# Who loads and splits the rows of x in the front stage of a sparse attention layer

## Chip, cores and metric

The kernel runs on one core of one Trainium2 chip. Its metric is the device time of one execution in microseconds, the median of several runs; lower is better. One execution of it was also taken by the hardware profiler, and all rows below are from that execution.

## What is computed

One layer of a graph transformer over 4096 nodes with 512 features: projections to q, k and v, attention of 8 heads in which each node sees only the nodes that an adjacency matrix of 4096 x 4096 integers allows (and itself), an output projection, and a feed-forward block with two layer norms.

```python
mask = adj.astype(jnp.float32) + jnp.eye(n, dtype=jnp.float32)
q = (h @ Wq.T + bq).reshape(n, N_HEADS, D_K)
k = (h @ Wk.T + bk).reshape(n, N_HEADS, D_K)
v = (h @ Wv.T + bv).reshape(n, N_HEADS, D_K)
scores = jnp.einsum('nhd,mhd->hnm', q, k) / jnp.sqrt(jnp.float32(D_K))
scores = jnp.where(mask[None, :, :] == 0, jnp.float32(-1000000000.0), scores)
attn = jax.nn.softmax(scores, axis=-1)
ctx = jnp.einsum('hnm,mhd->nhd', attn, v).reshape(n, D_MODEL)
attn_out = ctx @ Wo.T + bo
h1 = _layer_norm(h + attn_out, ln1_g, ln1_b)
ff = jax.nn.relu(h1 @ W1.T + b1) @ W2.T + b2
h2 = _layer_norm(h1 + ff, ln2_g, ln2_b)
```

## The kernel before

Three stages follow one another: `project_and_list`, `attend` and `feed_forward`. Each is a block of five instruction streams (one for each engine and one for SyncE, which only issues DMAs), and a stage begins when every stream of the one before has ended. The change is in the first stage alone.

**The first stage does two things side by side.** TensorE projects the rows of x in 8 groups (g = 0 to 7) of 512 rows. VectorE scans the adjacency matrix in 64 tiles (t = 0 to 63) of 64 query rows, packs each into bits, and lists which keys any query of a tile sees.

*Projection.* For exactness every float is split into a high part (`x_high`, a copy into the matmul's shorter format) and a low part (`x_low`, the difference of the two), and each product is three passes: high by high, low by high, high by low. A group is 12 chunks of 12 matmuls: 4 for q, then 4 pairs of k and v. ScalarE takes each chunk out of PSUM (2 buffers for q, 4 for k and v), writes q at the end of the fourth chunk (`q_tab`, 1 MB) and k and v at the end of the group (`kv_tab`, 2 MB), both by its own DMA queue. The buffers of x alternate (`g % 2`), so the rows of group g can be loaded when group g - 2 has been multiplied. The high part of group g + 1 is made by ScalarE in the middle of group g, between the last q chunk and the first k chunk, and ScalarE waits there for the load. TensorE waits at the start of a group for `x_low_done`.

*Scan.* SyncE loads the tiles (1 MB each) into 4 buffers, a new one when VectorE is done with the old (`flag_done`). VectorE adds the diagonal (`add_own`), and packs (`pack`, its first and longest instruction makes bytes of 0 and 1 from the integers). After each 8 tiles come `marks(n)` (which keys are seen, and a count, L490 to L498) and, 7 tiles later, `starts(n - 1)` (the place of each in the list, L505 to L515), for which TensorE adds up the counts in two small matmuls (L289, L290). They stand at chunk 10(n+1)+4 of TensorE's order, chunk 83 for the last. TensorE waits there for `cnt_done`.

*List.* GpSimd writes the places found into `cell_tab` in HBM by indirect DMAs of its own, 8 for each group of 8 tiles (`scatter`, L251), once `starts` has signalled `placed`. In the kernel before, GpSimd's stream holds, beside these, the loads of the rows of x for groups 2 to 7 (`load`, L257) and the low parts of these groups (`split`, L263). The scatters of groups 4 and 5 both stand ahead of the load of group 7.

*End of the stage.* When the scan is done, TensorE interleaves with the last group six pieces (`items`, L299 and L301, at chunks 86 to 93) that say which tile an item belongs to. When the last of them and all 64 scatters are done, the list is read back and VectorE decodes it (`decode`, from L574), SyncE writes it out (L228), and the attention begins with its first load (L741).

Of the kernel before, what the change touches and what calls it, by code (L numbers as in the profile page):

```python
# [5 lines left out]
F32 = mybir.dt.float32  # L6
# [6 lines left out]
ALU = mybir.AluOpType  # L13
# [3 lines left out]
P = 128  # L17
# [16 lines left out]
G = 512  # L34
NG = N // G
TG = G // P
# [36 lines left out]
def wait_alone(engine, passed, *waits):  # L73

    for semaphore, value in waits:
        engine.wait_ge(semaphore, value)
        engine.sem_inc(passed, 1)


def project_and_list(nc, a, q_tab, kv_tab, cell_tab, rec_tab, it_tile, it_reset, it_last, rounds, early, zero):  # L80
# [10 lines left out]
    with ExitStack() as ctx:  # L91
# [76 lines left out]
        kv_sum, kv_done = sem("kv_sum"), sem("kv_done")  # L168
        bias_done = sem("bias_done")
        w_high_done, w_low_done = sem("w_high_done"), sem("w_low_done")  # L170
        x_first = [sem(f"x_first_{b}") for b in range(2)]
        x_high_done, x_low_done = sem("x_high_done"), sem("x_low_done")
        adj_in = [sem(f"adj_in_{b}") for b in range(ADJ)]
        own_in = sem("own_in")
# [12 lines left out]
        passed = sem("passed")  # L187
        block = ctx.enter_context(nc.Block())
        CONSTS = ("own", "below", "ident", "dump", "weight", "cell", "iota_item")
        TILES = [(n, min(n + BANK, IMAX)) for n in range(0, IMAX, BANK)]  # L190

        CHUNKS = 3 * CD
        SUMS = {10 * (n + 1) + (4 if n + 1 < NG else 3): n for n in range(NG)}
# [41 lines left out]
        @block.gpsimd  # L235
        def _(pool):
            pool.dma_start(own_half[:, :, :], a["own_half"].rearrange("p (t h) -> p t h", h=2)).then_inc(own_in, 16)
            pool.dma_start(bq[:, :], a["bq"]).then_inc(b_in, 16)
            for row in (0, 32):
                pool.dma_start(bk[row:row + 1, :], a["bk"].rearrange("(a o) -> a o", a=1)).then_inc(b_in, 16)  # L240
            pool.memset(q[1][:, :, :, :], 0.0).then_inc(zeroed, 1)
            for b in range(2):
                for c in range(HP):
                    at = D + c * VW + DK
                    pool.memset(kv[b][:, :, at:at + 1], 1.0).then_inc(zeroed, 1)
            pool.wait_ge(zeros_out, 16 * 4)

            def scatter(n):
                wait_alone(pool, passed, (placed, n + 1))
                for t in range(n * TQ, (n + 1) * TQ):  # L250
                    pool.indirect_dma_start(out=cell_tab, out_offset=bass.IndirectOffsetOnAxis(ap=index[:, t:t + 1].bitcast(U32), axis=0),  # L251
                                            in_=word[:, t, :], in_offset=None).then_inc(scattered, 16)

            def load(g):

                wait_alone(pool, passed, (kv_sum, (g - 1) * 2 * TG))
                pool.dma_start(x[g % 2][:, :, :], a["xT"][:, g * G:(g + 1) * G].rearrange("(c p) n -> p c n", p=P))\  # L257
                    .then_inc(x_in[g % 2], 16)

            def split(g):  # L260
                b = g % 2
                wait_alone(pool, passed, (x_high_done, g + 1))
                pool.tensor_tensor(x_low[b][:, :, :], x[b][:, :, :], x_high[b][:, :, :].bitcast(F32), ALU.subtract)\  # L263
                    .then_inc(x_low_done, 1)

            for g in range(2, NG):
                load(g)
                split(g)
                if g < NG - 1:
                    scatter(g - 2)  # L270
                if g == NG - 2:
                    scatter(g - 1)
            for n in range(NG - 2, NG):
                scatter(n)
            pool.wait_ge(scattered, 16 * T)

# [73 lines left out]
        def _(act):  # L350
            def load(g):
                act.dma_start(x[g % 2][:, :, :], a["xT"][:, g * G:(g + 1) * G].rearrange("(c p) n -> p c n", p=P))\
                    .then_inc(x_first[g], 16)

            load(0)
            load(1)
# [1 line left out]
                act.dma_start(dst[:, :], a[name]).then_inc(c_in, 16)  # L358

            def split(g):  # L360
                if g < 2:
                    act.wait_ge(x_first[g], 16)
                else:
                    act.wait_ge(x_in[g % 2], g // 2 * 16)
                act.activation(x_high[g % 2][:, :, :], x[g % 2][:, :, :], ACT.Copy).then_inc(x_high_done, 1)

            split(0)
# [21 lines left out]
            def group(g):  # L389
                b = g % 2  # L390
                if g >= 2:
                    act.wait_ge(q_out[b], g // 2 * 16)
                if g == 1:
                    act.wait_ge(zeros_out, 16 * 4)
                for c in range(CD):
                    evicted(g * CHUNKS + c)
                    act.wait_ge(q_sum, g * CD + c + 1)
                    act.activation(q[b][:, :, c, :], q_ps[:, c % 2, :].rearrange("p (t q) -> p t q", q=QT),
                                   ACT.Identity, bias=bq[:, c:c + 1]).then_inc(q_done, 1)
                act.wait_ge(q_done, (g + 1) * CD)  # L400
                act.dma_start(q_tab[g * TQ * P:(g + 1) * TQ * P, :].rearrange("(t p) f -> p t f", p=P),
                              q[b][:, :, :, :].rearrange("p t c q -> p t (c q)")).then_inc(q_out[b], 16)
                if g and g + 1 < NG:
                    split(g + 1)
                if g >= 2:
                    act.wait_ge(kv_out[b], g // 2 * 16)
                for t in range(TG):
                    at = g * 2 * TG + 2 * t
                    evicted(g * CHUNKS + CD + 2 * t)
                    act.wait_ge(kv_sum, at + 1)  # L410
                    act.activation(kv[b][:, t, 0:D], kv_ps[:, at % 4, :], ACT.Copy).then_inc(kv_done, 1)
                    evicted(g * CHUNKS + CD + 2 * t + 1)
                    act.wait_ge(kv_sum, at + 2)
                    both = kv[b][:, t, D:KVW].rearrange("p (c v) -> p c v", v=VW)
                    heads = kv_ps[:, (at + 1) % 4, :].rearrange("p (c j d) -> p c j d", j=2, d=DK)
                    act.activation(both[:, :, 0:DK], heads[:, :, 0, :], ACT.Copy)
                    act.activation(both[:, :, DK + 1:VW], heads[:, :, 1, :], ACT.Copy).then_inc(kv_done, 1)
                act.wait_ge(kv_done, (g + 1) * 2 * TG)
                act.dma_start(kv_tab[g * G:(g + 1) * G, 0:KVW].rearrange("(t p) f -> p t f", p=P), kv[b][:, :, :]).then_inc(kv_out[b], 16)

            for g in range(NG):
# [14 lines left out]
        def _(dve):  # L436
# [15 lines left out]
            dve.tensor_copy(pick[32:33, :], ones[32:33, :]).then_inc(bias_done, 1)  # L452
            def split(g):

                dve.wait_ge(x_high_done, g + 1)
                dve.tensor_tensor(x_low[g][:, :, :], x[g][:, :, :], x_high[g][:, :, :].bitcast(F32), ALU.subtract)\
                   .then_inc(x_low_done, 1)

            split(0)
# [67 lines left out]
            for n in range(NG):  # L527
                for i in range(TQ):
                    t = n * TQ + i
                    if t >= 2:  # L530
                        add_own(t)
                        pack(t)
                    if n and i == TQ - 2:
                        starts(n - 1)
                marks(n)
# [984 lines left out]
```

## Time and profile before

| what | value |
|---|---|
| median of 3 runs | 2050.8 us (2048.36 to 2056.31) |
| profiled execution, its own time | 2054.98 us |
| its span in the trace | 2053.2 us |
| TensorE busy over the span | 1893.9 us (92%) |
| VectorE busy | 1312.5 us (64%) |
| ScalarE busy | 955.8 us (47%) |
| GpSimd busy | 491.5 us (24%) |
| DMA, mean rate | 164 GB/s |
| first stage ends at about | 377 us |

Engines are PE (TensorE's matmuls), PEld (its weight loads), DVE (VectorE), ACT (ScalarE), POOL (GpSimd) and SP (SyncE). A q behind a name (ACTq) is that engine's sequencer, which issues DMAs. Busy shares are means over stages with different limits, so the rows below are from the first stage.

### The profile page before, as it was taken

Reading aid. Unit: us, or ns where it says so; the run is one execution under the profiler, and the core shown is the slowest. Engines: PE = TensorE matmul, PEld = TensorE weight load, DVE = VectorE, ACT = ScalarE, POOL = GpSimd, SP = SyncE. Lnnn points to the kernel's source line nnn. Section 1 sums busy time; section 2 is a strip of 40 time slices with the busy share of each in tenths; the row PEclk is TensorE's granted clock in tenths of the full one; section 3 lists DMA queues with packets and bytes.
Section 4 is the critical chain, followed back from the end, with each engine's and each line's share of the span. In section 5 each row is a group of like instructions: output and inputs, shape, how many; then the busy total and the mean of one; then the engine's idle time right before and its main releaser. Section 6 shows DMA issues by size and latency. Waiting matters only on the chain. (4 is left out here: it accounts for less than half of the span.)

```text
span 2053.2 us, 53820 instructions
## 1 busy us (share of the span) xinstructions
PE 1893.9 (92%) x17562; PEld 1575.3 (77%) x17562; DVE 1312.5 (64%) x3147; ACT 955.8 (47%) x2209; POOL 491.5 (24%) x594
## 2 busy tenths in 40 slices
PE   6999985299999999999999579999999999999997
PEld 5777753177777777777778468888888888888886
DVE  6889965467777777777777565555555555555553
ACT  3222213267777777777778553232232233322222
POOL 0335550244444444444444200000000000000000
PEclk9999998699999999999999879999999999999999
DMA  9999985598887798877777210000000000000000
GB/s 366 373 360 378 362 223 179 202 320 270 268 270 241 237 292 264 265 242 238 233 217 224 59 31 29 30 31 28 28 31 31 31 28 23 31 31 31 31 10 21
DMA packets 176722, 336.57 MB, mean 164 GB/s; under 512 B 52979, under 2 KB 115827, under 8 KB 167968
## 3 DMA queue, kind: packets, MB, share of 16 engines
q0 software_dynamic: 51904, 152.23, 23.3%
q1 hardware_dynamic: 108240, 148.78, 21.6%
q10 hardware_dynamic: 16528, 34.92, 5.1%
q8 instruction: 27, 0.44, 0.1%
q14 instruction: 23, 0.19, 0.0%
HBM read 327.67 MB, written 60.10 MB: 189 GB/s over the span
## 5 line engine op out<-in xcount | busy, mean ns | idle before, releaser
L790 POOL DMA_INDIRECT kv<-kv_tab,att_rec x334 | 336.4, 1007 | 331.9 <-PE att_o_ps L883 139.8
L1191 PE MATMUL ff_hid_ps<-ff_hT,ff_high 128*128 128x256 f32 x2048 | 371.7, 283 | 1.7 <-DVE ff_hT L1340 1.7
L1269 ACT ACTIVATE it_tile<-ff_hid_ps,ff_b 128x256 f32<-128x256 f32 x256 | 107.4, 471 | 477.5 <-PE ff_hid_ps L1191 477.5
L1191 PEld LDWEIGHTS ff_hid_ps<-ff_hT,ff_high 128*128 128x128 f32 x2048 | 321.5, 190 | 9.5 <-DVE ff_hT L1340 2.1
L1207 PE MATMUL ff_w_ps<-ff_high,ff_hid 128*128 128x512 f32 x1024 | 323.2, 396 | 0.0
L911 ACT ACTIVATE att_kT<-att_tr_ps 128x512 f32<-128x512 f32 x330 | 200.6, 608 | 206.9 <-PE att_tr_ps L836 206.9
L1191 PE MATMUL ff_hid_ps<-ff_hT,rest_w1T 128*128 128x256 f32 x1024 | 288.7, 282 | 0.0
L836 PE MATMUL att_tr_ps<-att_ident,kv 128*128 128x128 f32 x1320 | 215.4, 286 | 69.6 <-DMA kv<-kv_tab,att_rec 66.0
L1388 DVE TENSOR_TENSOR ff_hid<-it_tile,ff_hid 128x512 fp32r<-128x512 f32 x128 | 88.6, 692 | 287.1 <-ACT ff_hid L1272 281.9
L924 ACT ACTIVATE att_s<-att_s_ps,att_negm 128x256 f32<-128x256 f32 x652 | 259.1, 509 | 0.0
L988 DVE TENSOR_REDUCE att_gmax<-att_s_ps 128x4 f32<-128x1024 f32 x164 | 200.6, 1223 | 67.3 <-ACT att_s L924 49.2
L836 PEld LDWEIGHTS att_tr_ps<-att_ident,kv 128*128 128x128 f32 x1320 | 139.4, 142 | 98.9 <-DMA kv<-kv_tab,att_rec 53.4
L883 PEld LDWEIGHTS att_o_ps<-kv,att_pT 128*64 128x64 f32 x5184 | 165.0, 138 | 62.7 <-issue 62.7
L1207 PEld LDWEIGHTS ff_w_ps<-ff_high,ff_hid 128*128 128x128 f32 x1024 | 184.6, 188 | 36.4
L1207 PE MATMUL ff_w_ps<-rest_w2T,ff_hid 128*128 128x512 f32 x512 | 202.3, 395 | 0.0
L1191 PEld LDWEIGHTS ff_hid_ps<-ff_hT,rest_w1T 128*128 128x128 f32 x1024 | 194.3, 190 | 0.0
L883 PE MATMUL att_o_ps<-kv,att_pT 128*64 128x65 f32 x5184 | 187.5, 225 | 0.0
L858 PE MATMUL att_s_ps<-att_kT,att_qT 64*64 64x256 f32 x2624 | 181.2, 392 | 0.0
L932 ACT ACTIVATE att_pT<-att_pT_ps 128x512 f32<-128x512 f32 x324 | 175.3, 599 | 0.0
L869 PE MATMUL att_pT_ps<-att_ident,att_s 128*128 128x128 f32 x1296 | 168.2, 273 | 0.2
L869 PEld LDWEIGHTS att_pT_ps<-att_ident,att_s 128*128 128x128 f32 x1296 | 146.5, 141 | 0.6 <-ACT att_s L924 0.6
L858 PEld LDWEIGHTS att_s_ps<-att_kT,att_qT 64*64 64x64 f32 x2624 | 84.9, 133 | 55.7 <-issue 35.4
(202 smaller groups left out, 2626.8 us busy)
## 6 DMA issues: line engine op xcount, KB each, us to landing
qkv_adj<-in_adj_tab SPq DMA_DIRECT2D x64, 1024.0 KB, 11.2
att_qT<-q_tab SPq DMA_DIRECT2D x165, 128.0 KB
ctx_items<-att_orun SPq DMA_DIRECT2D x162, 130.0 KB
kv_tab<-qkv_kv ACTq DMA_DIRECT2D x8, 2056.0 KB, 21.6
ff_cx<-ctx_items SPq DMA_DIRECT2D x64, 130.0 KB, 2.7
q_tab<-qkv_q ACTq DMA_DIRECT2D x8, 1024.0 KB, 22.5
it_reset<-in_x SPq DMA_DIRECT2D x16, 512.0 KB, 3.3
out_rows<-ff_h SPq DMA_DIRECT2D x16, 512.0 KB, 2.8
```

What stands on the lines that cost most here:

```text
L790: return pool.indirect_dma_start(out=out, out_offset=None, in_=src, in_offset=bass.IndirectOffsetOnAxis(ap=index.bitcast(U32), axis=0), ** ...
L836: mm = pe.transpose(tr_ps[:, n * P:(n + 1) * P], kv[it.b][:, c, at:at + P], ident[:, :])
L858: mm = pe.matmul(s_ps[to, r, j, u * KEYS:(u + 1) * KEYS], qT[it.b % R3][of, c, :], kT[r][of, c, :], start=False, stop=True, tile_position= ...
L869: mm = pe.transpose(pT_ps[:, j, n * P:(n + 1) * P], s[it.b % R2][:, m, c * P:(c + 1) * P], ident[:, :])
L883: mm = pe.matmul(values_of(j * HB + u)[to, :], pT[:, j, u * CK + c, to], kv[it.b][:, c, at:at + DK + 1], start=c == 0, stop=c == CK - 1, t ...
L911: act.activation(kT[it.b % R2][:, u * HB:(u + 1) * HB, :].rearrange("p c k -> p (c k)"), tr_ps[:, :], ACT.Copy)\
L924: ins = act.activation(s[it.b % R2][:, m, :], s_ps[:, it.b % R2, j, u * KEYS:(u + 1) * KEYS], ACT.Exp, bias=negm[it.b][:, m:m + 1], scale= ...
L932: act.activation(pT[:, j, :, :].rearrange("p c q -> p (c q)"), pT_ps[:, j, :], ACT.Copy).then_inc(pT_read, 1)
L988: dve.tensor_reduce(gmax[it.b][:, :], s_ps[:, it.b % R2, :, :].rearrange("p j (u k) -> p (j u) k", k=KEYS), AX.X, ALU.max)\
L1191: mm = pe.matmul(hid_ps[:, n % 2, j * RF:(j + 1) * RF], part(1, k)[:, i, f * P:(f + 1) * P], hT[l][:, i, :], start=(i, l, k) == todo[0], s ...
L1207: mm = pe.matmul(w2_ps[:, t, :], hid[l][:, n % RING, j * RF + t * P:j * RF + (t + 1) * P], part(2, k)[:, n * FB + j, :], start=start, stop ...
L1269: ins = act.activation(raw[n % 2][:, cols], hid_ps[:, n % 2, cols], ACT.Relu, bias=b1[:, f:f + 1])
```

## The change

ScalarE issues the loads of groups 2 to 7: at the end of group g it issues the load of group g + 2, just ahead of the write of `kv_tab`, on the same queue. VectorE makes the low parts of all groups; those of groups 2 to 7 stand in the scan ahead of tiles 18, 27, 36, 45, 54 and 63. GpSimd's stream has only the scatters, each behind its own wait for `placed`. The separate semaphores of the first two loads go.

```diff
+        SPLITS = {9 * g: g for g in range(2, NG)}
...
-            def load(g):
-
-                wait_alone(pool, passed, (kv_sum, (g - 1) * 2 * TG))
-                pool.dma_start(x[g % 2][:, :, :], a["xT"][:, g * G:(g + 1) * G].rearrange("(c p) n -> p c n", p=P))\
-                    .then_inc(x_in[g % 2], 16)
-
-            def split(g):
-                b = g % 2
-                wait_alone(pool, passed, (x_high_done, g + 1))
-                pool.tensor_tensor(x_low[b][:, :, :], x[b][:, :, :], x_high[b][:, :, :].bitcast(F32), ALU.subtract)\
-                    .then_inc(x_low_done, 1)
-
-            for g in range(2, NG):
-                load(g)
-                split(g)
-                if g < NG - 1:
-                    scatter(g - 2)
-                if g == NG - 2:
-                    scatter(g - 1)
-            for n in range(NG - 2, NG):
+            for n in range(NG):
                 scatter(n)
...
             def split(g):
-                if g < 2:
-                    act.wait_ge(x_first[g], 16)
-                else:
-                    act.wait_ge(x_in[g % 2], g // 2 * 16)
+                act.wait_ge(x_in[g % 2], g // 2 * 16 + 16)
                 act.activation(x_high[g % 2][:, :, :], x[g % 2][:, :, :], ACT.Copy).then_inc(x_high_done, 1)
...
                 act.wait_ge(kv_done, (g + 1) * 2 * TG)
+
+                if g + 2 < NG:
+                    load(g + 2)
                 act.dma_start(kv_tab[g * G:(g + 1) * G, 0:KVW].rearrange("(t p) f -> p t f", p=P), kv[b][:, :, :]).then_inc(kv_out[b], 16)
...
             def split(g):
 
+                b = g % 2
                 dve.wait_ge(x_high_done, g + 1)
-                dve.tensor_tensor(x_low[g][:, :, :], x[g][:, :, :], x_high[g][:, :, :].bitcast(F32), ALU.subtract)\
+                dve.tensor_tensor(x_low[b][:, :, :], x[b][:, :, :], x_high[b][:, :, :].bitcast(F32), ALU.subtract)\
                    .then_inc(x_low_done, 1)
...
             for n in range(NG):
                 for i in range(TQ):
                     t = n * TQ + i
+                    if t in SPLITS:
+                        split(SPLITS[t])
                     if t >= 2:
                         add_own(t)
                         pack(t)
```

GpSimd's order in the kernel before, from the load of group 5 to the end of the stage (`qkv_x` are rows of x, `cell_tab<-qkv_word,qkv_index` is a scatter of one tile):

```order
L257 DMA qkv_x<-in_xT 128x4x512
L263 TENSOR_TENSOR qkv_x_low<-qkv_x,qkv_x_high 128x2048
L251 DMA cell_tab<-qkv_word,qkv_index 303616x2 x8
L257 DMA qkv_x<-in_xT 128x4x512
L263 TENSOR_TENSOR qkv_x_low<-qkv_x,qkv_x_high 128x2048
L251 DMA cell_tab<-qkv_word,qkv_index 303616x2 x16
L257 DMA qkv_x<-in_xT 128x4x512
L263 TENSOR_TENSOR qkv_x_low<-qkv_x,qkv_x_high 128x2048
L251 DMA cell_tab<-qkv_word,qkv_index 303616x2 x16
```

And GpSimd's order now, from its last memset to the end of the stage, in one row:

```order
L246 MEMSET qkv_kv 128x4 x8
L252 DMA cell_tab<-qkv_word,qkv_index 303616x2 x64
```

Loads and low parts are gone from this stream; nothing stands between two scatters but the wait for `placed`.

ScalarE at the end of group 0 and into group 1, before (L411 to L417 take k and v out, L398 takes q out, L365 makes the high part of group 2):

```order
L411 ACTIVATE qkv_kv<-qkv_kv_ps 128x512
L416 ACTIVATE qkv_kv<-qkv_kv_ps 128x4x64
L417 ACTIVATE qkv_kv<-qkv_kv_ps 128x4x64
L419 DMA kv_tab<-qkv_kv 128x4x1028
L398 ACTIVATE qkv_q<-qkv_q_ps,qkv_bq 128x8x64 x4
L401 DMA q_tab<-qkv_q 128x8x256
L365 ACTIVATE qkv_x_high<-qkv_x 128x2048
```

The same place now:

```order
L390 ACTIVATE qkv_kv<-qkv_kv_ps 128x512
L395 ACTIVATE qkv_kv<-qkv_kv_ps 128x4x64
L396 ACTIVATE qkv_kv<-qkv_kv_ps 128x4x64
L334 DMA qkv_x<-in_xT 128x4x512
L401 DMA kv_tab<-qkv_kv 128x4x1028
L377 ACTIVATE qkv_q<-qkv_q_ps,qkv_bq 128x8x64 x4
L380 DMA q_tab<-qkv_q 128x8x256
L344 ACTIVATE qkv_x_high<-qkv_x 128x2048
```

One DMA issue (L334) has come in ahead of the write of k and v; the rest stands as before.

VectorE at tile 18, before, from the packing of tile 17 on (numbers at the rows' start are places in its stream, and L471 is the diagonal, L477 the bytes, L481 the bits):

```order
142 L477 TENSOR_SCALAR qkv_flag_1<-qkv_adj 128x2048
143 L481 SCALAR_TENSOR_TENSOR qkv_flag_1<-qkv_flag_1 128x32x8
144 L481 SCALAR_TENSOR_TENSOR qkv_flag_1<-qkv_flag_1 128x32x4
145 L481 SCALAR_TENSOR_TENSOR qkv_bits<-qkv_flag_1 128x32x2
146 L471 TENSOR_SCALAR qkv_adj<-qkv_adj,qkv_own_half 128x32
```

The same place now, with the waits of each:

```order
142 L460 TENSOR_SCALAR qkv_flag_1<-qkv_adj 128x2048 [waits qkv_own_done]
146 L439 TENSOR_TENSOR qkv_x_low_0<-qkv_x_0,qkv_x_high_0 128x2048 [waits qkv_x_high_done,qkv_bits_done]
147 L454 TENSOR_SCALAR qkv_adj<-qkv_adj,qkv_own_half 128x32 [waits qkv_adj_in_2]
```

The low part of group 2 (row 146, L439) now stands between tiles 17 and 18, and waits for the high part.

## Rows read from the trace of the kernel before

**Rows 1.** The head of the page.
```profile
span 2053.2 us, 53820 instructions
```

**Rows 2.** Timeline of SP (start us, us, what): list read back, first load of attention.
```profile
319.10 0.37 SPq L222 DMA_DIRECT2D qkv_adj<-cell_tab  x1
...
377.41 0.34 SPq L741 DMA_DIRECT2D att_rec<-rec_tab  x1
```

**Rows 3.** Timeline of VectorE: tile 63, its count and place, start of decoding; [idle before].
```profile
286.23 0.41 DVE L471 TENSOR_SCALAR qkv_adj<-qkv_adj,qkv_own_half 128x32 int32<-128x32 int32 x2
...
290.31 0.42 DVE L493 TENSOR_REDUCE qkv_cnt<-qkv_found 128x8 f32<-128x256 f32 x1
...
294.29 0.17 DVE L515 TENSOR_TENSOR qkv_index<-qkv_place,qkv_dump 128x8 int32<-128x8 f32 x1
...
329.07 0.59 DVE L574 SCALAR_TENSOR_TENSOR qkv_adj<-qkv_adj,qkv_iota_item 128x416 f32<-128x416 f32 x1 [30.62 <-issue]
```

**Rows 4.** Timeline of TensorE: group 2 begins, group 6 resumes, last of `items`.
```profile
92.04 1.18 PE L327 MATMUL qkv_q_ps<-qkv_x_high,qkv_w_high_q 128*128 128x512 f32 x4
...
279.38 2.07 PE L341 MATMUL qkv_kv_ps<-qkv_w_high_k,qkv_x_high 128*128 128x512 f32 x4 [9.60 <-ACT qkv_kv L411]
...
327.55 0.37 PE L301 MATMUL qkv_l_ps<-qkv_adj,qkv_minus 63*128 63x14 f32 x2
```

**Rows 5.** Timeline of ScalarE: ends of groups (`kv_tab`), high parts of groups 3, 7.
```profile
56.75 0.38 ACTq L419 DMA_DIRECT2D kv_tab<-qkv_kv  x1
...
92.57 0.37 ACTq L419 DMA_DIRECT2D kv_tab<-qkv_kv  x1
...
115.55 1.91 ACT L365 ACTIVATE qkv_x_high<-qkv_x 128x2048 fp32r<-128x2048 f32 x1 [11.61 <-DMA qkv_x<-in_xT]
...
245.50 0.37 ACTq L419 DMA_DIRECT2D kv_tab<-qkv_kv  x1
...
276.94 1.91 ACT L365 ACTIVATE qkv_x_high<-qkv_x 128x2048 fp32r<-128x2048 f32 x1 [18.64 <-DMA qkv_x<-in_xT]
...
295.08 0.37 ACTq L419 DMA_DIRECT2D kv_tab<-qkv_kv  x1
```

**Rows 6.** Waits of TensorE from 92.5 to 296 us: total, times, longest.
```profile
PE qkv_kv_ps L341 <- ACT qkv_kv L411: 12.2, 2, 9.6
PE qkv_l_ps L289 <- DVEq L494: 4.8, 4, 2.0
```

**Rows 7.** Timeline of GpSimd: load and low part of group 7, last scatter.
```profile
261.34 0.80 POOL L257 DMA_DIRECT2D qkv_x<-in_xT  x1
279.03 4.55 POOL L263 TENSOR_TENSOR qkv_x_low<-qkv_x,qkv_x_high 128x2048 fp32r<-128x2048 f32 x1 [16.89 <-ACT qkv_x_high L365]
...
307.31 0.97 POOL L251 DMA_INDIRECT cell_tab<-qkv_word,qkv_index  x1 [0.30 <-issue]
```

**Rows 8.** Timeline of VectorE in the scan: tiles 13, 18 and 62.
```profile
74.17 3.65 DVE L471 TENSOR_SCALAR qkv_adj<-qkv_adj,qkv_own_half 128x32 int32<-128x32 int32 x2 [1.61 <-DMA qkv_adj<-in_adj_tab]
...
96.52 0.45 DVE L471 TENSOR_SCALAR qkv_adj<-qkv_adj,qkv_own_half 128x32 int32<-128x32 int32 x2
...
278.64 5.10 DVE L481 SCALAR_TENSOR_TENSOR qkv_flag<-qkv_flag 128x256 int32<-128x256 int32 x2
```

**Rows 9.** Groups by line and form, 0 to 460 us: low parts on both engines.
```profile
L263 POOL TENSOR_TENSOR qkv_x_low<-qkv_x,qkv_x_high 128x2048 fp32r<-128x2048 f32 x6 | 28.2, 4693 | 102.3 <-ACT qkv_x_high L365 102.3
...
L456 DVE TENSOR_TENSOR qkv_x_low<-qkv_x,qkv_x_high 128x2048 fp32r<-128x2048 f32 x2 | 4.6, 2292 | 6.7 <-ACT qkv_x_high L365 6.7
```

**Rows 10.** Windows: busy us of each engine, PEclk, DMA share, GB/s.
```profile
24.00:280.00 256.00, 238.68 (x992) 183.83 (x993) 216.06 (x486) 59.96 (x110) 98.99 (x60) 0.97 0.98 367
```

**Rows 11.** DMA issues, 0 to 330 us: KB each, median us to landing.
```profile
q_tab<-qkv_q ACTq DMA_DIRECT2D x8, 1024.0 KB, 22.5
qkv_x<-in_xT POOLq DMA_DIRECT2D x6, 1024.0 KB, 15.9
...
qkv_x<-in_xT ACTq DMA_DIRECT2D x2, 1024.0 KB, 12.1
```

More of the change, by code:

```diff
@@ L170, in project_and_list @@
         w_high_done, w_low_done = sem("w_high_done"), sem("w_low_done")
-        x_first = [sem(f"x_first_{b}") for b in range(2)]
         x_high_done, x_low_done = sem("x_high_done"), sem("x_low_done")
@@ L352, in load @@
                 act.dma_start(x[g % 2][:, :, :], a["xT"][:, g * G:(g + 1) * G].rearrange("(c p) n -> p c n", p=P))\
-                    .then_inc(x_first[g], 16)
+                    .then_inc(x_in[g % 2], 16)
             load(0)
```

## The prediction

> **What bounds the kernel now.** I read the page's head first: a span of 2053.2 us [rows 1]. The three stages follow one another, so what matters for this change is when the first one ends. SyncE's timeline gives that: the attention's first load is issued at 377.41 [rows 2]. I then went backward. VectorE's timeline shows decoding begin at 329.07, after it had sat idle for 30.62 us [rows 3]; from there to 377.41 it is a fixed run of 48.3 us that the change does not touch. Two things have to be there for it: the list read back, whose load SyncE issues at 319.10 when the last scatter has landed [rows 2], and the last piece of `items`, which TensorE begins at 327.55 [rows 4]. TensorE is the later one by some 5 us (the read back needs about 3 us more), so **TensorE's projection sets the end of this stage**. The piece stands near the end of group 7, and group 6 ended at 295.08 by ScalarE's timeline [rows 5]: decoding begins 34.0 us after that, all of it TensorE at work. So the question is what the change does to the time 295.08.
>
> A group with no waits takes 92.57 - 56.75 = 35.8 us [rows 5]. The five groups 2 to 6 took 295.08 - 92.57 = 202.5 us, where 5 x 35.8 is 179.1: 23.4 us were lost. The waits of TensorE in that stretch name 17.0 of them: 12.2 on ScalarE's emptying of k and v, of which 9.6 at one place, and 4.8 on VectorE's counts [rows 6]. The other 6.4 are mostly slower matmuls after such a wait: four of them took 2.07 us at 279.38 against 1.18 at 92.04 [rows 4], which is the lower of the two clock levels (1.2 for 2.4 GHz), in a stretch whose granted clock is 0.97 of full speed on the mean [rows 10].
>
> The 9.6 us have a clear history. Group 5 ended at 245.50, from when its buffer was free for group 7 [rows 5]. GpSimd issued that load at 261.34, since 16 scatters stood ahead of it [rows 7]. It landed 15.6 us later, ScalarE stood at the high part until 276.94 [rows 5], took nothing out of PSUM meanwhile, and TensorE ran out of buffers.
>
> VectorE has a loss of its own. GpSimd's low part of group 7 ran from 279.03 to 283.58 [rows 7], and two instructions of VectorE that overlap it took 5.10 us and ended 0.16 us after it [rows 8]. VectorE does not slow down there, it stands. At tile 13 the same shows: 3.65 us for a pair that takes 0.45 at tile 18 [rows 8]. The six low parts took 4.69 us each on GpSimd, and one takes 2.29 on VectorE [rows 9].
>
> **The change, part by part.** *Loads on ScalarE.* An issue costs ScalarE about 0.4 us, as its neighbour for `kv_tab` does, and ScalarE has idle time in every group, so the issues are free. The load of group 7 starts at the end of group 5 and no longer 15.8 us later. How late may a load be? The one of group 3 landed at 115.55, and TensorE then waited 12.2 - 9.6 = 2.6 us [rows 5, 6]; counted from the end of group 1 at 92.57, a landing within 115.55 - 92.57 - 2.6 = 20.4 us costs TensorE nothing. How long will it take on ScalarE's queue? The trace has only the first two loads there, 12.1 us; on GpSimd's queue a load took 15.9; and the q writes, the slowest on ScalarE's queue, took 22.5 [rows 11]. I take 16, nearest to the same transfer in the same stretch, which costs nothing; the far end, 22.5, would cost 2.1 us in each of five groups, 10.5. So the 12.2 us of waits on ScalarE go.
>
> *Low parts on VectorE.* The low part of group 2 stands ahead of tile 18. VectorE began that tile at 96.52 [rows 8]. Without the stop at tile 13 (3.65 - 0.45 = 3.2) it would be there at 93.3, and end the low part at 95.6. TensorE wants it at 92.04 [rows 4]. That is **a new wait of 3.6 us**, on which all projection is queued. From there the clean pace would end group 6 at 92.57 + 3.6 + 179.1 = 275.3.
>
> Next the scan. From tile 18 to the rows at 278.64 in tile 62 VectorE took 182.1 us [rows 8]. In it lie four low parts of GpSimd (groups 3 to 6), each a stop of some 4.4 us, 17.6 in all; four of its own at 2.3, 9.2, come in. That leaves 173.7 us, and from 95.6 it reaches the same place at 269.3, ends the tile about 2 us later, and has the low part of group 7 at about 273.6, 1.7 us ahead of TensorE's need. Tile 63 to its count takes from 286.23 to 290.73, 4.5 us [rows 3], so the count is there at about 278.1. TensorE wants it at chunk 83, one chunk (about 3.7 us with its emptying) ahead of the end of group 6: at 271.6. So **the count of the last tiles is late next**, and by it group 6 ends at 278.1 + 3.7, near 282.
>
> That takes all of VectorE's waits for tiles as they were. Part of them should go. The DMA engines were 98% busy from 24 to 280 us and moved 367 GB/s [rows 10], 94.0 MB. The same bytes at the full share, 374 GB/s, would take 251 us and be done at 275; about 3 MB of these are writes that the scan does not need, 8 us of traffic. So tile 63 can land between 267 and 275, and cannot be much earlier than VectorE asks for it. I take 3 us off for this, and put 2 us on for the lower clock after a long wait (279.38 in rows 4). Group 6 then ends at 281.
>
> *Scatters.* They no longer wait behind anything. The place of tile 63 is known 8.2 us after that tile begins [rows 3], near 282; 8 scatters at 1.3 us each [rows 7] are issued by 293, and the last lands 319.10 - 307.31 = 11.8 us after its issue [rows 2, 7], at 304. With the read back it is 308, against 281 + 34.0 = 315 for TensorE. This path is hidden, with 7 us to spare.
>
> **The sum.** 295.08 - 281 = 14 us earlier. Decoding begins near 315 and all that follows moves by 14. The span becomes 2039, the execution's own time of 2054.98 becomes 2041; the median of the runs shown, 2050.8, lies 4.2 below that execution, so I predict 2050.8 - 14 = **2037**.
>
> **The rivals.**
>
> *A. The stage gives back only part: late rows.* Now the loads of x, the writes of k and v and those of q go through one queue. If a load waits for the q write issued 24 us before it, or shares badly with the tiles, it lands after 20 us and not after 16. At 22.5, the far end, the five groups lose 10.5 us. Part of that falls into the wait for the last count, so I price it at 8: 2045. Against it speaks that a q write lands 22.5 us after its issue, just ahead of the next load. The Trainium skill (page "DMA: Bandwidth & Descriptors", section "Queues, rings and completion order") says that descriptors of one queue are consumed in ring order and that each DMA engine goes round between the queues that have work. By that rule a load gives up a turn of its own, which GpSimd's queue had given it, and stands in line with the stores; that is this rival. No row of the kernel before shows a load of x behind a store on one queue.
>
> *B. Slower: the same queue backs up.* The load and the writes are 4 MB a group on one queue beside 8 MB of tiles. If the queue can't carry this in 35.8 us, each landing is later than the one before. With a mean landing of L us the loss is 5 x (L - 20.4), and it decides against the change from L = 23.2 on, where it eats the 14 us. At L = 27 it is 33: 2070. For it speaks the q write of 22.5 us, with the queue already busy then; against it, that a late load also holds VectorE at its new wait for the high part, which stops the tiles and leaves the DMA engines to the queue.
>
> *C. More is given back.* If VectorE's waits for tiles shrink far enough, only the new wait at group 2 is left: group 6 ends at 275.3, 19.8 us earlier, 2031. The DMA engines' 98% speak against it.
>
> *D. The stops don't come from GpSimd's low parts,* so VectorE gets 2.3 us more for each group and keeps its stops. Then the 17.6 us that I take off the scan stay in it, and group 6 ends near 281 + 17.6 = 299, 3.5 us later than before: 2054. The matching ends at 283.7 and 283.6 speak strongly against it.
>
> **How the numbers follow.** A difference under about 0.5%, 10 us, can't be told from none here. Chances: forecast (10 to 18 us) 0.55, C 0.15, A 0.18, D 0.04, B 0.08. The forecast and C are faster by over 0.5%, as is a small part of A, 0.72 in all; A's remainder and D give 0.20 for no difference; B 0.08. The range goes from C with the runs' own scatter of 4 us below, 2027, to A with a little above, 2047; outside lie B, D and the tails.
>
> **What would show it.** In the changed kernel: no instruction of VectorE in the scan over 2.3 us; a wait of TensorE for VectorE's low part of about 3.6 us near 92; the load of group 7 landing at most 20 us after the end of group 5, and no wait of TensorE on ScalarE's emptying near 270; a wait of several us for the last count; group 6's `kv_tab` write near 281, decoding near 315, the attention's first load near 363, and then the same times as before. Rows landing more than 20 us after their issue, growing from group to group, would make it wrong, and so would a scan that keeps its old pace.

## Result: 10.8 us faster, the first stage 12.9 us shorter

The changed kernel takes 2042.1 us (median of 6 runs, 2039.9 to 2046.1) beside 2052.9 us for the kernel before (6 runs, 2048.4 to 2056.7). The ratio is 0.994, with a 95% interval of 0.9922 to 0.9958. The forecast was 2037, 14 us faster than the 2050.8 of the first three runs, with a range of 2027 to 2047.

The profiled execution has a span of 2040.8 us [for rows 1: 2053.2]. Its first stage ends 12.9 us earlier, by SyncE's timeline (list read back, first load of the attention; for rows 2):

```profile
302.63 0.37 SPq L223 DMA_DIRECT2D qkv_adj<-cell_tab  x1
...
364.47 0.34 SPq L726 DMA_DIRECT2D att_rec<-rec_tab  x1
```

From there to the end it is 1676.3 us, and 1675.8 before: the rest of the kernel did not change. Where the 12.9 us come from stands in TensorE's and ScalarE's timelines (for rows 4 and 5), first TensorE's, with its only two waits between the start of group 2 and the end of group 6:

```profile
93.73 0.39 PE L271 MATMUL qkv_l_ps<-qkv_cnt,qkv_below 128*128 128x8 f32 x2 [2.12 <-DVE qkv_x_low L439]
...
275.64 0.59 PE L271 MATMUL qkv_l_ps<-qkv_cnt,qkv_below 128*128 128x8 f32 x2 [5.07 <-DVEq L477]
276.09 0.57 PE L272 MATMUL qkv_l_ps<-qkv_cnt,qkv_ones 128*128 128x8 f32 x2
276.51 2.05 PE L323 MATMUL qkv_kv_ps<-qkv_w_high_v,qkv_x_high 128*128 128x512 f32 x4
```

ScalarE's, with the load of group 7 (L334), its high part (L344), and the end of group 6 (the last row):

```profile
238.45 0.38 ACTq L334 DMA_DIRECT2D qkv_x<-in_xT  x1
238.86 1.16 ACTq L401 DMA_DIRECT2D kv_tab<-qkv_kv  x1
...
252.24 1.92 ACT L344 ACTIVATE qkv_x_high<-qkv_x 128x2048 fp32r<-128x2048 f32 x1 [2.41 <-DMA qkv_x<-in_xT]
...
282.10 0.37 ACTq L401 DMA_DIRECT2D kv_tab<-qkv_kv  x1
```

Three things are to be seen. The load of group 7 is issued as group 5 ends and has landed 13.8 us later (252.24 - 238.45), where ScalarE begins the high part; the 12.2 us in which TensorE waited for ScalarE [rows 6] are gone. TensorE waits 2.1 us for VectorE's low part of group 2. And it waits 5.1 us for the count of the last tiles, after which the first four matmuls take 2.05 us, where 1.18 were seen before [rows 4]. Group 6 ends at 282.10 and not at 295.08: 13.0 us, and decoding begins 34.0 us after it, as before.

VectorE's timeline shows the low parts at tiles 18 and 63 and the start of decoding (for rows 3 and 8):

```profile
91.39 2.29 DVE L439 TENSOR_TENSOR qkv_x_low<-qkv_x,qkv_x_high 128x2048 fp32r<-128x2048 f32 x1
...
268.86 2.29 DVE L439 TENSOR_TENSOR qkv_x_low<-qkv_x,qkv_x_high 128x2048 fp32r<-128x2048 f32 x1
...
316.11 0.59 DVE L559 SCALAR_TENSOR_TENSOR qkv_adj<-qkv_adj,qkv_iota_item 128x416 f32<-128x416 f32 x1 [33.12 <-issue]
```

No instruction of VectorE in the scan takes over 2.3 us. The DMA issues (KB each, median us to landing; for rows 11):

```profile
kv_tab<-qkv_kv ACTq DMA_DIRECT2D x8, 2056.0 KB, 27.2
qkv_x<-in_xT ACTq DMA_DIRECT2D x8, 1024.0 KB, 13.7
q_tab<-qkv_q ACTq DMA_DIRECT2D x8, 1024.0 KB, 26.6
```

### The profile page after: what moved, and what is told of

Read it like the earlier page. It is cut to its first block and busy times, and to the rows that moved or that the text cites. A ratio compares the mean times of both kernels' runs of the same rounds, so it can differ in the third digit from the quotient of the medians.

```text
span 2040.8 us, 53806 instructions
## 1 busy us (share of the span) xinstructions
PE 1890.4 (93%) x17562; PEld 1574.0 (77%) x17562; DVE 1299.9 (64%) x3153; ACT 957.2 (47%) x2209; POOL 462.1 (23%) x582
## 5 line engine op out<-in xcount | busy, mean ns | idle before, releaser
L252 POOL DMA_INDIRECT cell_tab<-qkv_word,qkv_index x64 | 87.1, 1361 | 199.2 <-DVEq L499 160.6
## 6 DMA issues: line engine op xcount, KB each, us to landing
qkv_adj<-in_adj_tab SPq DMA_DIRECT2D x64, 1024.0 KB, 11.2
kv_tab<-qkv_kv ACTq DMA_DIRECT2D x8, 2056.0 KB, 27.2
qkv_x<-in_xT ACTq DMA_DIRECT2D x8, 1024.0 KB, 13.7
```

## Experiments

Each kernel was timed beside the kernel before: the changed kernel in a set of its own, the others in three sets of four (e1 to e4, e5 to e8, e9 to e12), each of these on another chip. The table gives its median, the difference to the median of before in the same set, and, from its one profile, when the attention's first load is issued (377.4 before). The time that is left after that load was between 1674 and 1683 us in these profiles, so the load's time leaves out the scatter of the later stages. It is still one execution of each kernel: the same code gave 364.5 and 362.6 (changed and e9), and 360.3 and 366.3 (e5 and e10).

| kernel | median | to before | ratio, 95% interval | first load at |
|---|---|---|---|---|
| changed | 2042.1 | -10.8 | 0.9922 to 0.9958 | 364.5 |
| e1_loads_only | 2042.1 | -10.2 | 0.9929 to 0.9965 | 363.8 |
| e2_lows_only | 2045.8 | -6.4 | 0.9951 to 0.9982 | 367.6 |
| e3_order_only | 2051.3 | -0.9 | 0.9975 to 1.0003 | 373.1 |
| e4_load_behind | 2081.0 | +28.7 | 1.0125 to 1.0167 | 396.7 |
| e5_low2_early | 2039.2 | -15.5 | 0.9905 to 0.9948 | 360.3 |
| e6_low7_early | 2037.9 | -16.8 | 0.9898 to 0.9949 | 357.0 |
| e7_count_later | 2034.3 | -20.5 | 0.9881 to 0.9924 | 352.0 |
| e8_all | 2029.3 | -25.5 | 0.9853 to 0.9902 | 349.7 |
| e9_after_again | 2043.3 | -11.8 | 0.9912 to 0.9947 | 362.6 |
| e10_low2_again | 2044.8 | -10.2 | 0.9919 to 0.9955 | 366.3 |
| e11_extra_work | 2052.7 | -2.3 | 0.9977 to 1.0007 | 374.6 |
| e12_gpsimd_count_later | 2039.8 | -15.2 | 0.9898 to 0.9933 | 361.7 |

### Each half alone, and the order alone

**e1_loads_only.** Loads on ScalarE, low parts on GpSimd:

```diff
+            def split(g):
+                b = g % 2
+                wait_alone(pool, passed, (x_high_done, g + 1))
+                pool.tensor_tensor(x_low[b][:, :, :], x[b][:, :, :], x_high[b][:, :, :].bitcast(F32), ALU.subtract)\
+                    .then_inc(x_low_done, 1)
...
-            for n in range(NG):
+            for g in range(2, NG):
+                split(g)
+                if g < NG - 1:
+                    scatter(g - 2)
+                if g == NG - 2:
+                    scatter(g - 1)
+            for n in range(NG - 2, NG):
                 scatter(n)
...
-                    if t in SPLITS:
-                        split(SPLITS[t])
```

> Loads of x on ScalarE as in the changed kernel, but the low parts of groups 2 to 7 stay on GpSimd, in their old places among the scatters. Theory (two separate causes, each worth part): TensorE's 9.6 us wait on ScalarE's emptying is gone, since the load of group 7 starts at the end of group 5 (near 243); VectorE keeps its six stops of 3 to 5 us, so the count of the last tiles comes near 283 and group 6 ends near 288, against 295 in the kernel before and 282 in the changed one. About 7 us faster than before. Rival (only the loads mattered): as fast as the changed kernel, 11 us. Rival (only the stops mattered): no gain.

Measured: 10.2 us faster, level with the changed kernel and not the 7 expected. TensorE has no wait on ScalarE left, and its last wait for a count is 4.85 us, about that of the changed kernel. VectorE still stands: two instructions took 5.04 us at 254.00, while a low part ran on GpSimd from 253.24. So the stops are there as expected and the loss was not seen. Where it went stands in VectorE's waits for tiles, here (first row) and in the changed kernel (second; total, times, longest):

```profile
DVE qkv_adj L465 <- DMA qkv_adj<-in_adj_tab: 7.6, 5, 3.5
DVE qkv_adj L454 <- DMA qkv_adj<-in_adj_tab: 21.0, 11, 5.6
```

VectorE waited 13.4 us less for tiles, and that made up for its stops. The time agrees with the rival that only the loads mattered, but the stops did take VectorE's time. The section on the scan's pace comes back to it.

**e2_lows_only.** Low parts on VectorE, loads on GpSimd in their old order:

```diff
             for g in range(2, NG):
                 load(g)
-                split(g)
                 if g < NG - 1:
                     scatter(g - 2)
...
+                    if t in SPLITS:
+                        split(SPLITS[t])
```

> Low parts on VectorE as in the changed kernel, but the loads of groups 2 to 7 stay on GpSimd in their old order, the load of group 7 behind the scatters of groups 4 and 5. Theory: VectorE has no stops, so the places of group 5 are known earlier (near 240) and the load of group 7 is issued near 251 and not 261; it lands near 266, VectorE waits for its high part ahead of tile 63 until about 268, and TensorE has a short wait on ScalarE's emptying. Group 6 ends near 285: about 9 us faster than before. Rival (only the loads mattered): at most 3 us. Rival (only the stops mattered): 11 us, as the changed kernel.

Measured: 6.4 us faster by the medians, 9.8 by the first load, where 9 was expected; group 6 ends at 285.27, as foretold. TensorE's waits, then GpSimd's first scatter of group 5 and its load of group 7:

```profile
PE qkv_kv_ps L335 <- ACT qkv_kv L405: 5.3, 1, 5.3
PE qkv_l_ps L283 <- DVE qkv_x_low L451: 3.7, 1, 3.7
```

```profile
239.77 1.79 POOL L252 DMA_INDIRECT cell_tab<-qkv_word,qkv_index  x1 [20.25 <-DVEq L511]
...
253.04 0.79 POOL L258 DMA_DIRECT2D qkv_x<-in_xT  x1
```

The load goes 8.3 us earlier than before though nobody moved it. GpSimd's stream no longer stands at the high part of group 6, so the scatters of group 4 were done by 219.5, and only the 8 of group 5 were left from 239.77 on, when VectorE had their places. In the kernel before all 16 ran from 235.52 to 261.34 without a wait. The two halves, 10.2 and 6.4, are more than the whole, 10.8 to 11.8, and both repair the same thing, the late load: TensorE's wait for ScalarE falls from 12.2 us to none in e1 and to 5.3 here.

**e3_order_only.** The kernel before, scatters of group 5 behind the load of group 7:

```diff
                 if g < NG - 1:
                     scatter(g - 2)
-                if g == NG - 2:
-                    scatter(g - 1)
-            for n in range(NG - 2, NG):
+            for n in range(NG - 3, NG):
```

> The kernel before with one edit: the scatters of group 5 stand behind the load and the low part of group 7. The load of group 7 is then issued near 249 (8 scatters ahead of it and not 16), lands near 265. Theory: TensorE's 9.6 us wait shrinks to nearly none, but the low part's stop and the last count keep the end of group 6 near 289, 6 us faster; the scatters end later (24 instead of 16 at the end, some 10 us more), near 311, and their landing, near 322, becomes what decoding waits for, so only about 4 us are gained in all. Rival (the scan alone sets the end): no gain.

Measured: 0.9 us faster, not told from none; in the profile the first load comes at 373.1, 4.3 us earlier. The load is issued at 246.57, and the wait on ScalarE is down to 1.3 us. But the waits for counts have grown from 4.8 to 13.0, the last of them 7.0. The expectation named the scatters for the rest, and that was wrong: the list is read back at 312.15, and decoding waits until 324.74, 34.0 us after group 6, for TensorE. One wait took the place of the other.

### How late a load may land

**e4_load_behind.** The load just behind the write of k and v, on the same queue:

```diff
-                if g + 2 < NG:
-                    load(g + 2)
                 act.dma_start(kv_tab[g * G:(g + 1) * G, 0:KVW].rearrange("(t p) f -> p t f", p=P), kv[b][:, :, :]).then_inc(kv_out[b], 16)
+                if g + 2 < NG:
+                    load(g + 2)
```

> The changed kernel with one edit: the load of x is issued just behind the write of k and v on the same queue, and not just ahead of it. Theory (one queue serves its DMAs in order, and a landing later than 20.4 us after the end of a group costs TensorE the excess): the load lands at about 27 + 8 = 30 to 35 us after the group's end and not 13.7, ScalarE stands at each high part, and TensorE loses about 10 us a group from group 2 on; over five groups some 50 us, less what the last count's wait of 5 us absorbs: 30 to 50 us slower than the changed kernel. Rival (the DMA engines share all outstanding transfers evenly, order on the queue matters little): landing near 20 us and no change beyond 3 us.

Measured: 38.9 us slower than the changed kernel (39.5 by the differences to before, 32.2 by the first load). The landings, TensorE's waits, and two of the high parts on ScalarE:

```profile
kv_tab<-qkv_kv ACTq DMA_DIRECT2D x7, 2056.0 KB, 11.1
qkv_x<-in_xT ACTq DMA_DIRECT2D x8, 1024.0 KB, 24.6
```

```profile
PE qkv_kv_ps L323 <- ACT qkv_kv L390: 31.4, 6, 9.1
```

```profile
54.79 0.38 ACTq L398 DMA_DIRECT2D kv_tab<-qkv_kv  x1
55.21 0.53 ACTq L334 DMA_DIRECT2D qkv_x<-in_xT  x1
84.28 1.91 ACT L344 ACTIVATE qkv_x_high<-qkv_x 128x2048 fp32r<-128x2048 f32 x1 [18.11 <-DMA qkv_x<-in_xT]
102.19 0.40 ACTq L398 DMA_DIRECT2D kv_tab<-qkv_kv  x1
102.62 0.53 ACTq L334 DMA_DIRECT2D qkv_x<-in_xT  x1
129.47 1.91 ACT L344 ACTIVATE qkv_x_high<-qkv_x 128x2048 fp32r<-128x2048 f32 x1 [15.92 <-DMA qkv_x<-in_xT]
```

The prediction's bound of 20.4 us can be tried on all six loads. They landed 29.5, 27.3, 21.3, 25.4, 25.7 and 24.5 us after their group's end (the first two from the rows above: 84.28 - 54.79, 129.47 - 102.19). The sum of what is over 20.4 is 31.3 us; TensorE's waits are 31.4. The landings were better than the 30 to 35 expected, the loss is in the range given. Two DMAs in another order on one queue are worth 32 to 39 us here: the load takes 13.7 us ahead of the write and 24.6 behind it, the write 27.2 and 11.1. The rival of an even sharing, with no change beyond 3 us, falls. The Trainium skill (page "DMA: Bandwidth & Descriptors", section "Queues, rings and completion order") says that on each DMA engine descriptors are consumed in ring order, though a later one may finish its write before an earlier one. The landings here agree with that order.

### What the waits that are left are worth

**e5_low2_early** and **e10_low2_again**, the same kernel twice, in the second and the third set:

```diff
-        SPLITS = {9 * g: g for g in range(2, NG)}
+        SPLITS = {17: 2} | {9 * g: g for g in range(3, NG)}
```

> The changed kernel with the low part of group 2 ahead of tile 17 and not 18. Theory (the count of the last tiles sets the end of group 6, and VectorE's pace is set by the tiles' arrival): TensorE's 2.1 us wait near 92 goes, its wait for the last count grows from 5.1 to about 7.2, and the time does not change (within 1 us). Rival (TensorE's own pace sets the end): 2.1 us faster.

> The low part of group 2 ahead of tile 17 once more, now beside the unaltered changed kernel. Theory (nothing gained, since the last count sets the end of group 6): within 1 us of it. Rival (TensorE's 2 us at group 2 come through): 2 us faster, and more than 3 if the scan too gets earlier.

**e9_after_again**, the changed kernel unaltered in the third set:

> The changed kernel, unaltered, beside the next three on one chip. It gives the level to compare them with, and a second profile says how far the scan's own pace differs from one execution to another: the last count came at 275.6 in the first profile and at 270 to 271 in two kernels that differ from it only behind that point or by one moved instruction. If that is scatter, the count comes somewhere from 270 to 276 here; if the placing of the low part of group 2 brought it forward, it stays near 275.6.

Measured: e5 looked 2.9 us better than the changed kernel of another set (4.7 by the differences to before), but beside the changed kernel it is not: 2044.8 (e10) against 2043.3 (e9). What is gained at group 2 is worth nothing as long as a later wait takes it up: e10 ended group 2 at 128.03 and e9 at 132.53, but the longest wait for a count in e10 is 6.7 us, and its group 6 ends at 283.93, that of e9 at 280.26. The same code differed by 5.6 us in its median between the two sets, which are of two chips, where the kernel before was level (2054.7 and 2055.0). So kernels are compared within a set from here on, and e5 stands for the changed kernel in the second. For the same reason e1 can't be compared finely with the changed kernel: they are of different sets.

The expectation of e9 asked how far the scan's pace differs by itself. TensorE has the last count at 275.64 in the changed kernel and at 276.08 in e9 (there without a wait); with the same early low part it has it near 271.1 in e5 and at 277.75 in e10. So the early low part did not bring it forward, and one execution can differ from another by over 6 us in the scan.

In e9 the rival of late rows came true for one load: that of group 7, issued at 239.95, had landed 22.6 us later, and TensorE waited for the excess over 20.4, 2.2 us:

```profile
239.95 0.38 ACTq L334 DMA_DIRECT2D qkv_x<-in_xT  x1
240.36 1.79 ACTq L401 DMA_DIRECT2D kv_tab<-qkv_kv  x1
262.57 1.91 ACT L344 ACTIVATE qkv_x_high<-qkv_x 128x2048 fp32r<-128x2048 f32 x1 [11.24 <-DMA qkv_x<-in_xT]
```

```profile
265.02 1.70 PE L323 MATMUL qkv_kv_ps<-qkv_w_high_k,qkv_x_high 128*128 128x512 f32 x4 [2.21 <-ACT qkv_kv L390]
```

The end of group 6 was not later for it than in the changed kernel's profile. TensorE reached the last count at 276.08, when it was there, and had no wait and no slow matmuls at that place; group 6 ended at 280.26, in the changed kernel at 282.10. The same load was late in e12 too: 25.1 us, and TensorE waited 3.3.

**e6_low7_early.** Low part of group 7 ahead of tile 60:

```diff
-        SPLITS = {9 * g: g for g in range(2, NG)}
+        SPLITS = {9 * g: g for g in range(2, NG - 1)} | {60: 7}
```

> The changed kernel with the low part of group 7 ahead of tile 60 and not 63. VectorE waits 3.5 us for tile 60 there, and the high part is ready (254.2) as it comes to it. Theory: the low part disappears in that wait, the last count comes 2.2 us earlier, and the kernel is 2.2 us faster. Rival (nothing but the DMA traffic sets the last count): no change.

Measured: 1.3 us faster than e5 by the medians, 3.3 by the first load. In the profile VectorE waited 3.5 us for the high part there, so the low part did not vanish in a wait for a tile, as expected. TensorE's last wait for a count is 0.9 us, where e5 has 3.2; of the 2.3 us between them 1.5 are TensorE's own later coming (group 5 ended at 237.50 and at 235.97), and 0.8 the count's earlier one. The time is within the scatter, and a gain is not shown.

**e7_count_later.**

```diff
-        SUMS = {10 * (n + 1) + (4 if n + 1 < NG else 3): n for n in range(NG)}
-        PAST = {86: 0, 87: 1, 89: 2, 90: 3, 92: 4, 93: 5}
-        PAST_READ = {87: 0, 88: 1, 90: 2, 91: 3, 93: 4, 94: 5}
+        SUMS = {10 * (n + 1) + (4 if n + 1 < NG else 5): n for n in range(NG)}
+        PAST = {87: 0, 88: 1, 89: 2, 90: 3, 91: 4, 92: 5}
+        PAST_READ = {88: 0, 89: 1, 90: 2, 91: 3, 92: 4, 93: 5}
```

> The changed kernel with the two matmuls of the last count at chunk 85 of TensorE's order and not 83, and the six pieces of items at chunks 87 to 92 and not 86 to 93. Theory (TensorE's 5.1 us wait and the 2.3 us of slow matmuls behind it are all that is left between the changed kernel and a clean group 6): group 6 ends near 274.7, the last piece is done near 305; the list read back is there near 306 as well; decoding begins near 306 and not 316: 9 to 10 us faster than the changed kernel, 2032. Rival (the chain of places and scatters sets the end as soon as the wait goes): only 5 us or less.

Measured: 2034.3, 4.9 us faster than e5 by the medians and 8.4 by the first load. TensorE's only wait, and the end of group 6:

```profile
PE qkv_l_ps L271 <- DVE qkv_x_low L439: 0.5, 1, 0.5
```

```profile
272.54 0.37 ACTq L401 DMA_DIRECT2D kv_tab<-qkv_kv  x1
```

Group 6 ends 5.4 us before that of e5 (277.98), and the items end 3 us earlier within group 7. Group 6 takes 35.8 us, the time of a group without waits [rows 5]. By the medians the gain is no more than the rival allowed, but the rival's mechanism is not there: decoding begins at 303.63, some 2 us after the list, whose load SyncE issues at 298.54.

**e8_all**, the three edits together:

> The three edits together: low part of group 2 ahead of tile 17, of group 7 ahead of tile 60, last count at chunk 85 with the items at 87 to 92. Theory: each wait that was hidden behind the last count now shows, so the edit that gave nothing alone (group 2) adds its 2.1 us on TensorE; scatters end 2.2 us earlier; decoding begins near 303.5: 12 us faster than the changed kernel, 2030. Rival: no better than the last count's edit alone.

Measured: 2029.3 us, where 2030 was expected: 25.5 us faster than the kernel before, 9.9 faster than e5 and 5.0 faster than e7 (2.3 by the first load, so how much the two other edits add is less sure). TensorE has no wait of its own from group 2 to the end of the stage, and what ends VectorE's wait before decoding is now the list:

```profile
301.33 0.59 DVE L559 SCALAR_TENSOR_TENSOR qkv_adj<-qkv_adj,qkv_iota_item 128x416 f32<-128x416 f32 x1 [22.72 <-DMA qkv_adj<-cell_tab]
```

### Whose pace the scan has

After e1 my theory was that the tiles' arrival sets it, and that work on VectorE is taken up by its waits for tiles, 21.0 us in the changed kernel.

**e11_extra_work.**

```diff
                     if t in SPLITS:
                         split(SPLITS[t])
+                        for _ in range(5):
+                            link(dve.tensor_tensor(red[:, :, :], found[:, :, :], weight[:, :].unsqueeze(1).broadcast_to([P, TQ, B]), ALU.mult))
```

> The changed kernel with 2.3 us of useless work on VectorE (five multiplications into a scratch tile that is written anew before its use) behind each of the six low parts, 13.8 us in all. Theory (the scan's pace is set by the tiles' arrival, and VectorE waits 16 to 21 us for them): the first five are taken up by these waits, the last, behind which no tile is waited for, adds its 2.3: 2 to 5 us slower than the changed kernel. Rival (VectorE's work sets the pace, as the prediction counted it): 11 to 14 us slower.

Measured: 9.4 us slower than e9, and the first load 12.0 us later, so near the rival's 11 to 14. The extra work behind the last low part, and VectorE's wait for tiles, in e9 and then in e11 (total, times, longest):

```profile
278.62 2.25 DVE L516 TENSOR_TENSOR qkv_red<-qkv_found,qkv_weight 128x256 f32<-128x256 f32 x5
```

```profile
DVE qkv_adj L454 <- DMA qkv_adj<-in_adj_tab: 20.7, 12, 5.4
```

```profile
DVE qkv_adj L454 <- DMA qkv_adj<-in_adj_tab: 17.1, 11, 4.3
```

Of the 13.5 us put in ahead of tile 63 (six times 2.25) the waits took up 3.6; the packing of tile 63 began at 281.4 and not at 271.4. My theory, 2 to 5 us, falls: most of what is put on VectorE comes out at the end of the scan. The prediction counted VectorE's work plus its waits as they were; here the waits gave back a quarter of the extra work, and in e1 far more, so they are not fixed either.

**e12_gpsimd_count_later.** Kernel e1 with the edit of e7:

> Loads on ScalarE, low parts on GpSimd, and the last count at chunk 85 with the items at 87 to 92. Theory (where the low parts are made does not matter once the loads are on ScalarE): as fast as the same edit on the changed kernel, 2034, within 3 us. Rival (GpSimd's stops are hidden only behind the wait for the last count): 4 us or more slower than that.

Measured: 2039.8, 3.5 us faster than e9, where the same edit gave 4.9 (and 8.4 by the first load, here 0.9) to the kernel with low parts on VectorE. It is 5.6 us slower than e7, on the rival's side, but e7 is of another set, and e5 and e10 differ by as much with the same code. In the profile the packing of tile 63 begins at 277.7, 6.2 us later than in e9. That alone would not show a cost of the stops, since e1, the same code up to there, has it at 270.3.

The traces show it when the waits for tiles are taken off:

| kernel | low parts on | tile 63 packed from | waits for tiles | the rest |
|---|---|---|---|---|
| before | GpSimd | 286.7 | 23.4 | 263.3 |
| e3 | GpSimd | 279.9 | 16.4 | 263.5 |
| e1 | GpSimd | 270.3 | 7.6 | 262.7 |
| e12 | GpSimd | 277.7 | 13.4 | 264.3 |
| e2 | VectorE | 274.9 | 23.9 | 251.0 |
| changed | VectorE | 271.5 | 21.0 | 250.5 |
| e9 | VectorE | 271.4 | 20.7 | 250.7 |
| e5 | VectorE | 267.1 | 16.8 | 250.3 |
| e10 | VectorE | 273.6 | 23.1 | 250.5 |
| e7 | VectorE | 266.5 | 16.1 | 250.4 |

The rest is level within 1.6 us on either side, and 12 to 14 us apart. Most of it is the stops themselves: in the kernel before the six are 24.9 us (one of 3.2, five of 4.3 to 4.4), where six low parts on VectorE are 13.7, so 11.2 us of the 12.8 between the kernel before and the changed one. e11 fits too: 281.4 less 17.1 of waits and 13.5 of extra work is 250.8. What differs between executions of the same code, e1 and e12 or e5 and e10, is the waits for tiles, and they decide how much of the stops' price reaches the end: in e1 next to nothing. What sets them is open. So the stops cost VectorE 12 to 14 us, and their share in the gain of the changed kernel, somewhere from nothing to several us, is not settled.

## Why the prediction came out as it did

The time lies in the range, and the chain of waits behind the forecast is what the traces show; two sizes in it were off in opposite ways.

- *TensorE's projection sets the end of the stage.* Right. Decoding began 34.0 us after group 6 in the changed kernel and in e3, as [rows 3, 5] gave it.
- *The late load of group 7 cost 9.6 us, and a landing within 20.4 us costs nothing.* Right. The landing took 13.7 us in the median where 16 was taken; e4 shows the bound with 31.3 us worked out and 31.4 measured, and e9's 22.6 and e2's 25.8 (267.37 - 241.62) with waits of 2.2 and 5.3. In e12, 25.1 cost 3.3 and not 4.7.
- *New wait of 3.6 us at group 2.* Right. It was 2.1 us in the changed kernel's profile and 3.5 in e9's, of the same code. VectorE reached the low part at 91.39, not 93.3. And e10 shows that it costs nothing in the end.
- *The count of the last tiles is late next.* Right: foretold for 278.1 less 3, there at 275.5, with a wait of 5.1 us and slow matmuls behind it. e7 and e8 take that wait away and are faster by it.
- *3 us off for fewer waits for tiles.* Not borne out, and here luck helped. From the end of the low part of group 2 to the last count the prediction had 182.5 us without this term (95.6 to 278.1); it took 181.8 (93.68 to 275.53), so 0.7 of the 3 came. The rest was made up by the scan's start, 1.9 us earlier than reckoned. VectorE's waits for tiles fell only from 23.4 us to 21.0, and between executions of one code they differ by 6.
- *Stops of VectorE.* 3.2 to 4.4 us each against 2.3 for the low part on VectorE, a gain of about 2 each. The table under e12 bears it out, 12 to 14 us for the six, and e11 shows that VectorE's time counts. But the loads alone (e1) gave as much as the whole change, since VectorE's waits for tiles shrank beside the stops. The prediction did not see this: it took stops and waits as two terms that add up.
- *Scatters hidden with 7 us to spare.* Right, with some 10: read back at 302.63 plus 3, decoding at 316.11. It becomes the bound in e8.
- *The sum.* Group 6 at 281 was 282.1; 14 us foretold, 13.0 in the stage, 12.4 in the span, 10.8 in the medians. The span compares one execution of each kernel, the medians six runs of each. Of the 5.3 us between 2036.8 (2050.8 - 14) and 2042.1, 2.1 come from the kernel before, whose median of six runs was 2052.9 and not the 2050.8 of three, and 3.2 from the gain.
- *The rivals.* D falls: no instruction of VectorE in the scan takes over 2.3 us. B and C did not come, the last because the count was late. A came for single loads, in e9 and e12.

## What to carry to other kernels

Here an engine's stream that held the loads behind other work issued them late, and all that followed waited; give a load to the stream that knows its buffer is free, ahead of the writes on that queue. Work out how late a transfer may land before anybody waits, and hold each landing against it. A wait taken away early in a stage gave nothing here while a later one stood (e10), so begin with the last. And when an engine also waits for data, look at its work and its waits apart: one can hide what the other costs in a single execution.

## What the runs showed beside

The DMA engines were not full in every stretch of the kernel before. Windows of the kernel before and of the changed one (columns as in rows 10):

```profile
84.00:100.00 16.00, 16.00 (x72) 12.83 (x71) 14.56 (x39) 3.30 (x7) 11.96 (x9) 1.00 0.79 276
```

```profile
84.00:100.00 16.00, 13.88 (x62) 10.78 (x60) 14.99 (x33) 2.64 (x7) 10.82 (x7) 1.00 1.02 372
```

VectorE had stopped from 74.17 to 77.82 [rows 8] and waited for no tile from there to 100. That its stop lets all four tile buffers fill, so that nothing is left to load, would explain the gap; it was only argued.

VectorE's low part seems to hold up GpSimd too. A scatter that GpSimd issued just after VectorE's low part began (268.86 to 271.15) took 3.27 us, the next 0.96:

```profile
269.59 3.27 POOL L252 DMA_INDIRECT cell_tab<-qkv_word,qkv_index  x1 [18.61 <-DVEq L499]
273.16 0.96 POOL L252 DMA_INDIRECT cell_tab<-qkv_word,qkv_index  x1 [0.30 <-issue]
```

The first scatter after such a wait mostly takes about 1.8 us in any case. It is 3.26 or 3.27 in six kernels with VectorE's low part just ahead of tile 63 (changed, e2, e5, e7, e9, e10). In e6 and e8, where that low part stands ahead of tile 60, it is 1.78:

```profile
266.61 1.78 POOL L252 DMA_INDIRECT cell_tab<-qkv_word,qkv_index  x1 [19.86 <-DVEq L499]
```

After the 5.1 us wait for the last count TensorE's granted clock was 0.61 of full speed on the mean of 8 us, a mix of its two levels (1.2 and 2.4 GHz):

```profile
272.00:280.00 8.00, 4.36 (x12) 3.66 (x13) 6.86 (x25) 0.00 (x0) 6.17 (x7) 0.61 0.71 136
```
